# Transformer block with a state scan: scan steps set between pieces of other work, layer norms applied on GpSimd, and a number of split products that depends on the job

### What does this kernel compute?

```python
x = x + attention(layernorm(x))      # rotary q and k, softmax, decay 0.9^|n-m|
x = x + ffn(layernorm(x))            # 2 shared experts + 64 routed experts, top 8
x = x + scan(layernorm(x))
x = x + ffn(layernorm(x))            # the same weights

def ffn(x):                          # per token
    gates = top8(softmax(x @ router_w + router_b)), normalised to sum 1
    routed = sum_e gates[e] * (silu(x @ w1[e] + b1[e]) @ w2[e] + b2[e])   # hidden 32 each
    return routed + sum of the 2 shared experts                           # hidden 256 each

def scan(x):                         # state of 32 per sequence, 512 steps in a row
    state[t] = tanh(state[t-1] * exp(A) + (B_w x[t] + B_b))
    return C_w state + C_b + D_w x + D_b
```

### What does the change do?

Four things change. VectorE's `ln_apply` (four operations per chunk, for the ffn and scan norms) moves to GpSimd, directly behind the reciprocal square root. In jobs that the scan touches the three low parts on VectorE go, and their slots (0, 2, 3) become single float32 products (7 split slots); in the other five jobs (0, 1, 13, 14, 15) VectorE has five low parts (12 split slots). Scan steps go into a queue on each engine, and `tick` takes one after each piece of work: the main piece, the late piece, and each piece of the stages; what is left at the end of a slot is run down to one. VectorE waits, ahead of statistics, for the last `ln_apply` on the same tiles.

```diff
-SPLIT = (0, 1, 2, 3, 5, 7, 10, 12, 15, 17)
-LO_POOL = (1, 5, 7, 10, 12, 15, 17)
-LO_DVE = tuple(j for j in SPLIT if j not in LO_POOL)
+BUSY = [any(steps_at(s) for s in range(NH * q, NH * (q + 1))) for q in range(len(JOBS))]
+LO_POOL = [(1, 5, 7, 10, 12, 15, 17) for _ in JOBS]
+LO_DVE = [() if busy else (0, 2, 3, 9, 14) for busy in BUSY]
+SPLIT = [tuple(sorted(a + b)) for a, b in zip(LO_POOL, LO_DVE)]
+KEEP = 1
...
         def slots(main, step, late, stages):
+            steps = []
+
+            def tick(least=0):
+                if len(steps) > least:
+                    step(*steps.pop(0))
+
             for s in range(FIRST_SLOT, LAST_SLOT):
-                steps = steps_at(s) if step else ()
-                for c, t in steps[:1]:
-                    step(c, t)
-                if main:
-                    main(s)
-                for c, t in steps[1:2]:
-                    step(c, t)
-                if late:
-                    late(s)
-                for c, t in steps[2:]:
-                    step(c, t)
-                stages(s)
+                if step:
+                    steps.extend(steps_at(s))
+                if main and main(s):
+                    tick()
+                if late and late(s):
+                    tick()
+                stages(s, tick)
+                while len(steps) > (KEEP if steps_at(s + 1) else 0):
+                    tick()
...
         @block.gpsimd
+            def ln_apply(n, x, y, i=0):
+                for k in range(4):
+                    if k == 0:
+                        pool.wait_ge(rstd_ready[i], n + 1)
+                    last = nc.gpsimd.tensor_scalar(y[:, k], x[:, k], mv[i][:, k, 0:1], rstd[i][:, k:k + 1],
+                                                   ALU.subtract, ALU.mult)
+                last.then_inc(ln_step[i], 1)
...
                     for c in due(s, task, "aggregate"):
                         inv_std(job(i, c))
+                        ln_apply(job(i, c), block_of(c), xn)
...
                 for c in due(s, "scan_in", "aggregate"):
                     inv_std(c, 1)
+                    ln_apply(c, block_of(c), xns, 1)
...
         @block.vector
             def ln_stats(n, x, i=0):
+                if i < 2 and n > 0:
+                    dve.wait_ge(ln_step[i], 4 * n)
...
-                for k in (0, 2):
-                    for c in due(s, "scan_in", f"apply{k}"):
-                        ln_apply(c, block_of(c), xns, (k, k + 1), 1)
...
         # ScalarE and VectorE: after each piece in stages
+                        tick()
```

More of the change, by code:

```diff
@@ L108, in steps_at @@
     return []
+BUSY = [any(steps_at(s) for s in range(NH * q, NH * (q + 1))) for q in range(len(JOBS))]
+LO_POOL = [(1, 5, 7, 10, 12, 15, 17) for _ in JOBS]
+LO_DVE = [() if busy else (0, 2, 3, 9, 14) for busy in BUSY]
+SPLIT = [tuple(sorted(a + b)) for a, b in zip(LO_POOL, LO_DVE)]
 PREPARE = {
-    "stats": -21, "aggregate": -20, "apply0": -18, "apply2": -17, "transpose": -14, "high": -12,
+    "stats": -21, "aggregate": -20, "transpose": -14, "high": -12,
     "logits": -12, "low": -11, "maxima": -11, "replace": -10, "below_max": -10, "tanh": -9,
@@ L118 @@
 FINISH = {"evacuate": 5, "transpose": 7, "add": 7}
-SCAN_IN = {"stats": 8, "aggregate": 9, "apply0": 10, "apply2": 11, "transpose": 12, "bu": 14}
+SCAN_IN = {"stats": 8, "aggregate": 9, "transpose": 12, "bu": 14}
 SCAN_OUT = {"direct": 0, "product": 1, "add": 2}
@@ L187, in nth @@
 def nth(chunks, q, j):
-    return q * len(chunks) + chunks.index(j) + 1
+    return sum(map(len, chunks[:q])) + chunks[q].index(j) + 1
 def program(nc, X, Wqk, Wv, ropes, Dtab, ident, W1, W2, B1, B2, SB2, RW, RB, Acol, BwT, Bb, Ck, CD, DwT,
@@ L473, in attend, with stages @@
                                                 ALU.subtract).then_inc(split_lo, 1)
-            def stages(s):
+            def stages(s, tick):
                 attend(s)
@@ L496, in stages @@
                     inv_std(c, 1)
+                    ln_apply(c, block_of(c), xns, 1)
             def low_part(s):
                 for q, j in behind(s, HI_LAG):
-                    if j in LO_POOL:
+                    if j in LO_POOL[q]:
                         n = q * NH + j
@@ L566, in main @@
                     nc.scalar.activation(act_out, hid_ps[n % NHP][:], ACT.Silu, bias=b1[:, j:j + 1]).then_inc(silu_ready, 1)
+                return behind(s, 0)
             def high_part(s):
                 for q, j in behind(s, HI_LAG):
-                    if j in SPLIT:
+                    if j in SPLIT[q]:
                         n = q * NH + j
@@ L575, in high_part @@
                         nc.scalar.copy(hid_hi[:, n % NPB], hid[:, n % NSB]).then_inc(hi_ready, 1)
+                        return True
+                return False
             def step(c, t):
@@ L623, in ln_aggregate @@
                 nc.vector.tensor_scalar(veps[i][:], mv[i][:, :, 1], EPS, None, ALU.add).then_inc(ln_step[i], 1)
[L625 to L631, removed]
             def attend(s):
@@ L700, in main @@
                                                 ALU.mult).then_inc(gated_ready, 1)
+                        return True
+                return False
             def low_part(s):
                 for q, j in behind(s, LO_LAG):
-                    if j in LO_DVE:
+                    if j in LO_DVE[q]:
                         n = q * NH + j
@@ L736, in stages @@
                         ln_stats(job(i, c), block_of(c))
+                        tick()
                     for c in due(s, task, "aggregate"):
                         ln_aggregate(job(i, c))
-                    for k in (0, 2):
-                        for c in due(s, task, f"apply{k}"):
-                            ln_apply(job(i, c), block_of(c), xn, (k, k + 1))
+                        tick()
                     for c in due(s, task, "low"):
@@ L882, in second_product @@
                     wait_hidden(pe, q, j)
-                    nc.tensor.matmul(y[:], w2[:, cols], hid[:, n % NSB], start=False,
+                    nc.tensor.matmul(y[:], w2[:, cols], hid[:, n % NSB], start=(j == 0),
                                      stop=(j == NH - 1)).then_inc(used, 1)
```

### What does the profiler show before the change?

How to read it: one execution, slowest core, us unless ns; L and a number is a source line. 1 busy time by engine, 2 the same in 40 slices (tenths; PEclk the granted TensorE clock), 3 DMA queues, 4 the chain that set the end, 5 groups by cost and what they waited for, 6 DMA issues and landing times.

```text
span 748.0 us, 10293 instructions
## 1 busy us (share of the span) xinstructions
PE 688.4 (92%) x2952; PEld 461.4 (62%) x2952; DVE 556.8 (74%) x1731; ACT 449.5 (60%) x1193; POOL 252.9 (34%) x226
## 2 busy tenths in 40 slices
PE   2899998899999989899889899998989999999997
PEld 1566765667676656566556566565755557767674
DVE  2788887576878787879787877878787877676642
ACT  2354442456566667575767657666757674656563
POOL 1343521234352423233423333242323333334332
PEclk9999999899999999999999999999999999999999
DMA  9200000558291908182553729090927474558390
GB/s 317 64 1 1 1 1 2 128 112 187 60 216 37 219 4 198 40 178 62 125 115 91 149 57 197 15 225 6 205 46 163 91 152 102 129 125 191 86 226 18
DMA packets 50401, 81.18 MB, mean 109 GB/s; under 512 B 6053, under 2 KB 14761, under 8 KB 49961
## 3 DMA queue, kind: packets, MB, share of 16 engines
q1 hardware_dynamic: 50056, 79.02, 47.4%
q10 hardware_dynamic: 288, 1.51, 0.5%
HBM read 76.31 MB, written 4.19 MB: 108 GB/s over the span
## 4 chain that ended last, share of the span: by engine, by line
PE 49%; DVE 24%; ACT 15%; issue 7%; DMA 2%; POOL 1%; POOLq 0%; SPq 0%; DVEq 0%; ACTq 0%
PE bank L883 9%; DVE u L719 6%; ACT st L579 5%; ACT bank L566 5%; PE bank L899 5%; PE bank L804 5%; PE bank L900 5%; PE bank L901 5%; DVE hid L699 4%; PE bank L829 4%; PE bank L820 3%; PE bank L853 3%; DVE hid_lo L707 3%; PE bank L880 3%; PE bank L874 2%
## 5 line engine op out<-in xcount | busy, mean ns | idle before, releaser
L503 POOL TENSOR_TENSOR hid_lo<-hid,hid_hi 128x512 fp32r<-128x512 f32 x112 | 145.0, 1295 | 375.7 <-ACT hid_hi L575 375.7
L566 ACT ACTIVATE bank<-bank,b 128x512 f32<-128x512 f32 x256 | 167.0, 652 | 71.4 <-PE bank L901 69.9
L699 DVE TENSOR_TENSOR hid<-bank,spread 128x512 f32<-128x512 f32 x256 | 174.9, 684 | 45.5 <-ACT bank L566 40.3
L899 PE MATMUL bank<-xh,w1l 128*128 128x512 f32 x320 | 178.9, 559 | 3.7 <-DVE hid L699 3.5
L579 ACT ACTIVATE st<-u 128x2 f32<-128x2 f32 x512 | 104.1, 203 | 116.9 <-DVE u L719 115.6
L883 PE MATMUL bank<-hid,w 128*128 128x512 f32 x320 | 164.6, 596 | 0.0
L719 DVE SCALAR_TENSOR_TENSOR u<-st,aexp,bank 128x2 f32<-128x2 f32 x512 | 107.4, 210 | 74.1 <-ACT st L579 73.6
L900 PE MATMUL bank<-xl,w1h 128*128 128x512 f32 x320 | 126.9, 397 | 0.0
L901 PE MATMUL bank<-xh,w1h 128*128 128x512 f32 x320 | 126.7, 396 | 0.0
L575 ACT CAST hid_hi<-hid 128x512 fp32r<-128x512 f32 x160 | 97.3, 608 | 1.3 <-DVE hid L699 1.3
L899 PEld LDWEIGHTS bank<-xh,w1l 128*128 128x128 f32 x320 | 61.0, 191 | 44.4 <-DVE hid L699 19.5
(11 more groups left out here) (99 smaller groups left out, 881.3 us busy)
## 6 DMA issues: line engine op xcount, KB each, us to landing
spread<-gates SPq DMA_DIRECT2D x256, 256.0 KB, 9.0
w<-W SPq DMA_DIRECT2D x2, 1280.0 KB, 8.8
res<-X SPq DMA_DIRECT2D x8, 256.0 KB, 7.0
gates<-gateT SPq DMA_DIRECT2D x16, 128.0 KB, 2.2
gateT<-gates SPq DMA_DIRECT2D x16, 128.0 KB, 6.0
out<-res SPq DMA_DIRECT2D x8, 256.0 KB, 8.1
rope<-ropes ACTq DMA_DIRECT2D x1, 1024.0 KB, 5.6
dtab<-Dtab ACTq DMA_DIRECT2D x1, 448.0 KB, 6.5
```

The lines of the kernel that those rows point to most:

```text
L503: nc.gpsimd.tensor_tensor(hid_lo[:, n % NPB], hid[:, n % NSB], hid_hi[:, n % NPB].bitcast(F32), ALU.subtract).then_inc(lo_pool, 1)
L566: nc.scalar.activation(act_out, hid_ps[n % NHP][:], ACT.Silu, bias=b1[:, j:j + 1]).then_inc(silu_ready, 1)
L699: nc.vector.tensor_tensor(hid[:, n % NSB], hid_ps[n % NHP][:], spread[:, r // GC % NGB, r % GC], ALU.mult).then_inc(gated_ready, 1)
L899: nc.tensor.matmul(first[:], w1l[:, cols], xh[q % 2][:], start=True, stop=False)
```

### What were the times without the change?

| | before |
|---|---|
| measured, median of 3 | 750.05 us (748.96 to 751.45) |
| profiled execution, its own time | 749.8 us |
| its span | 748.0 us |
| TensorE matmuls busy | 688.4 us (92%) |
| VectorE busy | 556.8 us (74%) |
| ScalarE busy | 449.5 us (60%) |
| GpSimd busy | 252.9 us (34%) |

### What happened to the run time?

Change in run time: -3.1%.

The changed kernel took 726.82 us (median; 725.79 to 728.16) against 750.59 us before in the same runs: the ratio is 0.9687, 95% interval 0.9663 to 0.9711, a gain of 23.8 us.

What follows compares the result with a forecast made beforehand. TensorE was taken to set the pace, held up in the scan by engines sharing time with its steps. 18 us won - 5.6 for longer products + 1.7 for extra splits = 14, of which 13 taken: 737 us, range 727 to 748.

Steps and rivals of the forecast that it cites:

- Faster, since engines that share their time with the scan hold TensorE up: In the scan, TensorE is held up by engines that also run scan steps; faster was given 0.84.
- TensorE's own waits, 26.0 us in the scan: TensorE's waits from 230 to 610 us on normalised input, low parts and gated values: about what the change can win.
- 8.1 us for the low parts on VectorE: In the scan jobs, TensorE's 8.1 us wait for VectorE's low parts goes, as 33 of them are taken out.
- 5.6 us for longer products: Cost on TensorE in the scan jobs: 33 split products become float32 ones, each 0.17 us longer, 5.6 us.
- 7 of the 9.8 us of waiting for the scan's normalised input: TensorE's wait for this input shrinks by 7 of 9.8 us, as GpSimd goes straight on from the root.
- About 3 us for gated values and for steps that no longer bunch: In the scan, gated values come sooner and steps no longer bunch around the stages: about 3 us gained.
- The way to the slower side: unequal queues turn the freed time into step waits: Step queues on two engines differ in depth, so freed 18 us become step waits: about 755 us; slower given 0.07.

### Why was the prediction right in direction and too small in size?

**The main cause.** In the scan stage VectorE and ScalarE hand each step of the recurrence to one another, in program order, and both also feed TensorE. What VectorE does in one unbroken run holds up ScalarE's next step, and behind that step the silu that TensorE needs: near 302 us of the kernel before, ScalarE stood for 1.85 us behind four such pieces. Steps put between the stage pieces (layer norms, routing, residual adds) shorten these runs: the new order alone brought the kernel from 751.65 to 736.81 us, 14.8 us, and with the steps kept out of the stages it took 748.13 us. VectorE's 33 low parts of the scan jobs are the second part: fewer splits alone, in the old order, brought 9.9 us (740.90 against 750.84). With the new order and the old normalising, a kernel that no longer uses these low parts but still writes them took 739.11 us; with VectorE's share left out and ScalarE's kept it took 730.57 us, so VectorE's work itself was worth 8.5 us. Together order and splits gave all of it: with the normalising back on VectorE the kernel took 727.19 us, against 726.82 us.

**Faster, since engines that share their time with the scan hold TensorE up.** Right. The 512 steps took 361.9 us from first to last instead of 384.0, while a job outside the scan changed by 0.35 us.

**TensorE's own waits, 26.0 us in the scan, are about what can be won.** The figure came close to the gain (23.8 us) by luck. The waits fell only by 10.5 us, from 26.0 to 15.5. TensorE's busy time fell by 11.3 us too, from 688.4 to 677.1 us, though its work had become longer by 33 slots that lost their split and shorter by ten that got one (23 x 0.175 = 4.0 us more). Part of this fall can be the granted clock, 0.991 before and 0.999 after in the two profiled executions; 0.008 of 748 us is 6 us, an estimate of what that can be worth. The rest isn't settled; matmul ends are modelled, so some waiting may be counted as busy. The pace of jobs showed more room: in the kernel before, a scan job took 37 to 43 us and a job without scan 32.4, some 80 us in all over the eleven, though part of that is work for the scan itself.

**8.1 us for the low parts on VectorE, against 5.6 us for longer products.** The price of a product was right: 0.17 us forecast, 0.175 measured in the jobs without scan. The gain was priced by the wrong thing: these two terms make 2.5 us net, and the fewer splits alone brought 9.9. Taking away only TensorE's wait for the low parts, with the work kept, made the kernel with the new order 2.3 us slower (739.1 us against 736.8). The wait had moved: 7.0 us for the low parts became 6.4 us for a copy by ScalarE, which near 290 us stood behind a step that VectorE's low part held up. What counted was VectorE's time there, 33 pieces of 0.9 us, whose removal brought 8.5 us. Not every microsecond off VectorE counts so: the normalising, 29.6 us, brought nothing once the order was new.

**7 of the 9.8 us of waiting for the scan's normalised input.** Wrong: 0.4 us of the wait went, and the kernel gained nothing by the move. In the trace, the scan's norm before and then after (only its own lines):

```profile
261.63 0.17 DVE L623 TENSOR_SCALAR veps<-mv 128x4 f32<-128x4 f32 x1
...
263.79 0.60 DVE L628 TENSOR_SCALAR xns<-res,mv,rstd 128x128 f32<-128x128 f32 x2
...
265.65 0.60 DVE L628 TENSOR_SCALAR xns<-res,mv,rstd 128x128 f32<-128x128 f32 x2
...
266.30 0.66 PE L804 MATMUL bank<-idn,xns 128*128 128x128 f32 x4 [1.91 <-DVE xns L628]
```

```profile
259.10 0.17 DVE L654 TENSOR_SCALAR veps<-mv 128x4 f32<-128x4 f32 x1
...
259.34 1.03 POOL L460 TENSOR_TENSOR rstd<-veps,mhalf 128x4 f32<-128x4 f32 x1 [0.24 <-DVE veps L654]
...
260.48 3.15 POOL L466 TENSOR_SCALAR xns<-res,mv,rstd 128x128 f32<-128x128 f32 x4
...
263.69 0.66 PE L839 MATMUL bank<-idn,xns 128*128 128x128 f32 x4 [1.83 <-POOL xns L466]
```

GpSimd does start at once behind the root, but needs 3.15 us for the four blocks where VectorE needed four times 0.34. From the end of VectorE's piece ahead of the root (L623, L654) to TensorE's transpose it was 4.5 us before and 4.4 after. With the normalising back on VectorE in the otherwise changed kernel, TensorE waited less for it, 7.7 us from 225 to 620 us against 11.3: the new order had shortened this wait by itself. The forecast had no duration for this operation on GpSimd and left it out of the sum. The Trainium skill's page "GPSIMD Engine Reference", under "Key points", says that VectorE is about twice as fast in elementwise work. The trace agrees in direction: 794 against 340 ns is 2.3 times.

**About 3 us for gated values and for steps that no longer bunch.** This is the term that failed most. The waits on gated values fell by 2.2 us, as thought, but the order alone was worth 14.8 us. The forecast looked only at the waits of the engine that bounds the kernel. The sign of it stood in ScalarE's waits for a step: 113.9 us from 230 to 610 us, the longest 1.9. With the new order alone they were 101.6 us and at most 1.3; with the steps kept out of the stages, where only 2.5 us were gained, 109.7 and 1.9. Their total doesn't give the gain in advance, though: it is nearly five times what the change as a whole won.

**The way to the slower side: unequal queues turn the freed time into step waits.** It didn't happen. VectorE's waits for ScalarE's half of a step rose from 73.6 to 87.1 us in all, and ScalarE's for VectorE's half fell from 115.6 to 100.3. The rise doesn't come from the queues: with the new order alone VectorE's waits fell to 63.7 us. They rise when VectorE has less to do (85.9 us with the fewer splits alone, in the old order).

**What stays open.** In the old order the kernel with normalising on GpSimd and twelve splits outside the scan (733.33 us) was 7.6 us faster than the one with fewer splits alone (740.90 us), and the ten splits account for 1.8. That the normalising is worth the rest in the old order, though nothing in the new, would fit shorter runs on VectorE, but no run changed it alone there. Part of it can be the granted clock, whose mean over the four runs was 0.998 in the faster kernel and 0.990 in the other: by what it goes with in the kernel before (0.36 us for each 0.001, in the last section) that would be 3 us, an estimate. Nor does a run show on which of the two engines the steps between stage pieces count.

### What carries over to other kernels?

Where two engines pass a serial chain back and forth and do other work besides, put one link of the chain behind each piece, so that the longest unbroken run on either engine is short; look for it in the longest waits of the chain's own instructions, also on engines that are not the busiest. Don't price work taken off such an engine by how long the bounding engine is seen to wait for its result, as that wait can come back in another place, nor by the time that it frees: here 29 us of low parts were worth 8.5 us, and 29.6 us of normalising nothing. A kernel that still does the work and doesn't use it tells the two apart. And before an operation moves to another engine, find how long that engine takes for it.

### What did the runs show of the hardware that was not expected?

An operation of 128x128 float32 with two per-partition operands takes GpSimd 0.79 us, longer than its copy with rounding of 128x512 (0.62 us), four times the elements. The Trainium skill's page "GPSIMD Engine Reference", section "Engine selection", calls one-input work there roughly line-rate. The copy's 0.62 us is near ScalarE's 0.61 us for a rounding of the same size, which fits; the normalising, if its per-partition operands are not counted as inputs, doesn't fit, and for it the measurement decides.

TensorE's granted clock fell twice in the scan in the profiled execution of the kernel before, near 267 and 390 us, and not in that of the changed one. The same stretch, before and after:

```profile
265.00:275.00 10.00, 8.70 (x33) 5.32 (x34) 8.39 (x26) 6.70 (x22) 2.55 (x2) 0.83 0.00 1
```

```profile
265.00:275.00 10.00, 10.00 (x45) 6.08 (x44) 7.74 (x28) 7.04 (x23) 2.04 (x3) 1.00 0.00 1
```

A mean of 0.83 is a third of the stretch at 1.2 GHz, the rest at 2.4. In the same stretch TensorE waited 1.91 us for the normalised input, until 266.30 us, and the fall came behind it. In the changed kernel a wait of 1.83 us for the same input, until 263.69 us, had no fall behind it. The Trainium skill's page "TensorE: Matmul & The Clock Gate", section "The HAM clock gate", has the same two levels, the higher one granted while the engine is busy.

The clock explains little of the gain. Over 40 runs of the kernel before, the time was lower by 0.36 us for each 0.001 of mean clock, so the changed kernel's 0.997 against 0.991 would go with some 2 of the 23.8 us, an estimate. The kernel before at 0.998, its highest, still took 747.15 us, and the changed one at 0.995, its lowest, 728.16 us.
